# Tiled bias rows for two slots, one tile family per item, and items moved to the end of a step

### What does this kernel compute?

```python
# third block: 1 x 2048 tokens, 16 heads of 64
xn = layer_norm(x, ln_gamma, ln_beta)
q, k, v = heads(xn @ Wq), heads(xn @ Wk), heads(xn @ Wv)
att = einsum('bhid,bhjd->bhij', q, k) / 8 + alibi_bias(S, 16)   # -slope_h * |i - j|
p = softmax(att)
out = einsum('bhij,bhjd->bhid', p, v)
x = x + merge(out) @ Wo
```

### Which lines change?

Each step of two slots now begins with the bias products of both slots and both heads, in four tiles of 32 rows, before the early maxima; the three score products then accumulate onto them. BK is laid out anew for this, with even and odd key tiles in separate row groups. The bias pass waits for the exponentials of both slots before. The diagonal correction is done in 64-row tiles, and the items (projections, maximum rows, denominator, output) in halves of 64 output rows. The item of a step moves from between the two slots' scores to behind the late maxima, on TensorE, ScalarE and VectorE alike. VectorE's part of the denominator is added on GpSimd to its own, as one more addition for each unit, instead of being summed apart and added after the transfer.

The diff, without declarations, loads and the layout of constants:

```diff
@@ -53,7 +53,7 @@
 POS_UNIT = 1024.0
 NDVE = 4
 NRING = 8
-NADD = NT - NDVE - 1
+NADD = NT - NDVE
 PIECES = 8
 AHEAD = 20
 
...
@@ -124,10 +124,10 @@
     for K in range(NS // 2):
         if early_pair(K) is not None:
             order += [("max", early_pair(K), 0), ("max", early_pair(K), 1)]
-        if middle_item(K):
-            order.append(middle_item(K))
         if late_pair(K) is not None:
             order += [("max", late_pair(K), 0), ("max", late_pair(K), 1)]
+        if side_item(K):
+            order.append(side_item(K))
     order += [("den", NU - 1), ("out", NU - 1)]
     return {item: g for g, item in enumerate(order)}
 
...
@@ -183,7 +183,7 @@
         QA, KA, QB = (big[:, 4 * T * i:4 * T * i + 4 * T].rearrange("p (a h t) -> p a h t", a=2, h=2)
                       for i in range(3))
         PS = big[:, :].bitcast(F32).rearrange("p (s h q) -> p s h q", s=NDVE + NRING, h=2)
-        BK = sb("BK", [P, 2, 2, T], F16)
+        BK = sb("BK", [P, 2, 2, NT // 2, P], F16)
         arena = sb("arena", [P, 16384], F32)
         A16 = arena[:, :].bitcast(F16)
 
...
@@ -575,36 +577,42 @@
                     i = 0 if kind == "q" else 1
                     await_bank(pe, g)
                     cols = slice(W0 + 512 * c, W0 + 512 * c + 512)
-                    last = three_parts(bank, (w1_hi[:, n, i, :], w1_lo[:, n, i, :]), (xT_hi[:, cols], xT_lo[:, cols]))
+                    for first, w, xp in ((True, w1_hi, xT_hi), (False, w1_lo, xT_hi), (False, w1_hi, xT_lo)):
+                        for half in HALVES:
+                            last = nc.tensor.matmul(bank[half, :], w[:, n, i, half], xp[:, cols], start=first,
+                                                    stop=xp is xT_lo)
                 elif kind == "v":
                     _, n, c = it_
                     await_bank(pe, g)
                     for j in range(4):
-                        cols = slice(W0 + P * (4 * c + j), W0 + P * (4 * c + j) + P)
-                        last = three_parts(bank[:, P * j:P * j + P], (xT_hi[:, cols], xT_lo[:, cols]),
-                                           (w1_hi[:, n, 2, :], w1_lo[:, n, 2, :]))
+                        t0 = W0 + P * (4 * c + j)
+                        for first, xp, w in ((True, xT_hi, w1_hi), (False, xT_lo, w1_hi), (False, xT_hi, w1_lo)):
+                            for half in HALVES:
+                                last = nc.tensor.matmul(bank[half, P * j:P * j + P],
+                                                        xp[:, t0 + half.start:t0 + half.stop], w[:, n, 2, :],
+                                                        start=first, stop=w is w1_lo)
                 elif kind == "mrow":
                     pe.wait_ge(nm_done, it_[1] + 1)
                     await_bank(pe, g)
-                    last = nc.tensor.matmul(bank[:, 0:P], nmx[:, :], ident[:, :], start=True, stop=True)
+                    for half in HALVES:
+                        last = nc.tensor.matmul(bank[half, 0:P], nmx[:, half], ident[:, :], start=True, stop=True)
                 elif kind == "den":
                     u = it_[1]
                     pe.wait_ge(sum_pool, NADD * (u + 1))
-                    pe.wait_ge(sum_dve, PIECES * (u + 1))
                     await_bank(pe, g)
-                    for i in range(4):
-                        src = accP[:, u % 2, i, :] if i < 2 else accD[:, i - 2, :]
-                        last = nc.tensor.matmul(bank[32 * i:32 * i + 32, :], ones1[:, 0:32], src,
-                                                start=True, stop=True, skip_group_check=True,
-                                                tile_position=(0, 32 * i))
+                    for h in range(2):
+                        last = nc.tensor.matmul(bank[HALVES[h], :], ones1[:, :], accP[:, u % 2, h, :],
+                                                start=True, stop=True)
                 elif kind == "out":
                     u = it_[1]
                     pe.wait_ge(o_done, u + 1)
                     await_bank(pe, g)
-                    last = nc.tensor.matmul(bank, wo1[:, u // NQ, :], o_nrm[:, :], start=True, stop=True)
+                    for half in HALVES:
+                        last = nc.tensor.matmul(bank[half, :], wo1[:, u // NQ, half], o_nrm[:, :],
+                                                start=True, stop=True)
                 last.then_inc(mx_full, 1)
 
-            def scores(s):
+            def biases(s):
 
                 u, J = divmod(s, NT)
                 n, qb = divmod(u, NQ)
...
@@ -614,38 +622,49 @@
                     if qb == 0:
                         await_item(pe, NUMBER[("q", n, 3)])
                         await_item(pe, NUMBER[("v", n, 3)])
-                        pe.wait_ge(ldt[n % 2], 64 * (n // 2 + 1))
+                        pe.wait_ge(ldt[n % 2], 80 * (n // 2 + 1))
                 if s >= 2:
-                    pe.wait_ge(exp_done, s - 1)
+                    pe.wait_ge(exp_done, s)
+                q0 = QW * qb
+                for side in (1, 0):
+                    for odd in range(2):
+                        r = P * min(max(J + odd - TPQ * qb, 0), TPQ)
+                        c0, c1 = ((r, QW), (0, r))[side]
+                        for h in range(2):
+                            row = 64 * odd + 32 * h
+                            if c0 < c1:
+                                nc.tensor.matmul(ps[:, 2 * odd + h, c0:c1], BK[row:row + 32, a, side, J // 2, :],
+                                                 BQ[row:row + 32, q0 + c0:q0 + c1], start=side == 1 or r == 0,
+                                                 stop=False, skip_group_check=True, tile_position=(row, 0))
+
+            def scores(s):
+
+                u, J = divmod(s, NT)
+                n, qb = divmod(u, NQ)
+                a = n % 2
                 key = slice(J * P, J * P + P)
                 q0 = QW * qb
                 qs = slice(q0, q0 + QW)
-                r = min(max(J - TPQ * qb, 0), TPQ)
+                r = J - TPQ * qb
                 on_diag = 0 <= J - TPQ * qb < TPQ
                 S = [ps[:, 2 * (s % 2) + h, :] for h in range(2)]
                 hd = [slice(64 * h, 64 * h + 64) for h in range(2)]
                 for h in range(2):
                     nc.tensor.matmul(S[h], HI[hd[h], a, 1, key], HI[hd[h], a, 0, qs],
-                                     start=True, stop=False, skip_group_check=True)
+                                     start=False, stop=False, skip_group_check=True)
                 for h in range(2):
                     nc.tensor.matmul(S[h], HI[hd[h], a, 1, key], LO[hd[h], a, 0, qs],
                                      start=False, stop=False, skip_group_check=True)
                 for h in range(2):
-                    nc.tensor.matmul(S[h], LO[hd[h], a, 1, key], HI[hd[h], a, 0, qs],
-                                     start=False, stop=False, skip_group_check=True)
-                if r:
-                    for h in range(2):
-                        last = nc.tensor.matmul(S[h][:, 0:r * P], BK[hd[h], a, 1, key], BQ[hd[h], q0:q0 + r * P],
-                                                start=False, stop=r == TPQ, skip_group_check=True)
-                if r < TPQ:
-                    for h in range(2):
-                        last = nc.tensor.matmul(S[h][:, r * P:QW], BK[hd[h], a, 0, key], BQ[hd[h], q0 + r * P:q0 + QW],
-                                                start=False, stop=not on_diag, skip_group_check=True)
+                    last = nc.tensor.matmul(S[h], LO[hd[h], a, 1, key], HI[hd[h], a, 0, qs],
+                                            start=False, stop=not on_diag, skip_group_check=True)
                 if on_diag:
-                    for h in range(2):
-                        for part in range(2):
-                            last = nc.tensor.matmul(S[h][:, r * P:r * P + P], relu_w[:, :], diag[:, a, h, part, :],
-                                                    start=False, stop=part == 1, skip_group_check=True)
+                    for part in range(2):
+                        for half in range(2):
+                            for h in range(2):
+                                last = nc.tensor.matmul(S[h][:, r * P:r * P + P], relu_w[hd[h], half, :],
+                                                        diag[hd[h], a, half, part, :], start=False,
+                                                        stop=part == 1 and half == 1, skip_group_check=True)
                 last.then_inc(qk_done, 1)
 
             def values(s):
...
@@ -670,29 +689,22 @@
             pe.wait_ge(ldw, 32)
             for K in range(NS // 2):
                 s = 2 * K
+                biases(s)
                 if early_pair(K) is not None:
                     maxima(early_pair(K))
                 scores(s)
-                if middle_item(K):
-                    item(middle_item(K))
                 scores(s + 1)
                 if late_pair(K) is not None:
```

(106 more changed lines are left out.)

### Where does the old version spend its time?

The page is one execution under the profiler, slowest core; times in us unless marked ns, Lnnn a source line. Parts: engine busy times, 40 slices in busy tenths (PEclk is TensorE's granted clock), DMA queues, the critical chain, the costliest instruction groups (busy, mean ns, idle before and its releaser), DMA issues.

```text
span 1667.7 us, 29341 instructions
## 1 busy us (share of the span) xinstructions
PE 1479.9 (89%) x10840; PEld 598.2 (36%) x10856; DVE 1273.8 (76%) x3006; ACT 723.4 (43%) x898; POOL 989.2 (59%) x494
## 2 busy tenths in 40 slices
PE   3567643699999999999999999999999999999976
PEld 2566541223333333333333333333333333333324
DVE  7788877687777787778777877787778777777536
ACT  5222223244445444544454445444444454444423
POOL 5466420066666666667666766676667666776660
PEclk9687776699999999999999999999999999999988
DMA  3000000000000000000000000000000000000001
GB/s 95 1 0 0 36 16 0 1 1 7 8 8 16 8 8 8 16 8 14 10 14 8 8 16 8 8 8 16 8 8 8 16 8 9 7 8 8 8 16 31
DMA packets 41084, 19.93 MB, mean 12 GB/s; under 512 B 29872, under 2 KB 35760, under 8 KB 40624
## 3 DMA queue, kind: packets, MB, share of 16 engines
q1 hardware_dynamic: 40960, 18.26, 4.6%
HBM read 16.81 MB, written 1.18 MB: 11 GB/s over the span
## 4 chain that ended last, share of the span: by engine, by line
PE 71%; DVE 12%; ACT 2%; issue 2%; POOL 1%; POOLq 0%; DVEq 0%
PE ps L658 24%; PE ps L564 9%; PE ps L628 7%; PE ps L634 6%; PE ps L631 6%; DVE junk L1074 4%; PE ps L642 3%; PE ps L647 2%; PE ps L638 2%; PE ps L604 2%; DVE arena L1129 2%; PE ps L597 2%; PE ps L416 2%; DVE nmx L1087 1%; PE ps L418 1%
## 5 line engine op out<-in xcount | busy, mean ns | idle before, releaser
L1074 DVE CUSTOM_DVE_ANT_0 junk<-ps,dist 128x512 f16<-128x512 f32 x1024 | 664.0, 686 | 218.6 <-PE ps L564 216.9
L846 ACT ACTIVATE big<-ps 128x1024 f32<-128x1024 f32 x512 | 518.7, 1025 | 652.5 <-PE ps L638 276.8
L1271 POOL TENSOR_TENSOR accP<-accP,big 128x1024 f32<-128x1024 f32 x320 | 754.9, 2359 | 74.6 <-ACT big L846 40.0
L658 PE MATMUL ps<-big,arena 128*64 128x512 f32 x1024 | 494.0, 605 | 0.0
L660 PE MATMUL ps<-big,arena 128*64 128x512 f32 x1024 | 494.0, 605 | 0.0
L1267 POOL TENSOR_TENSOR accP<-big 128x1024 f32<-128x1024 f32 x32 | 75.2, 2351 | 450.1 <-ACT big L846 450.1
L1129 DVE TENSOR_REDUCE arena<-big 128x128 f32<-128x512 f32 x256 | 266.7, 1045 | 0.0
L564 PE MATMUL ps<-arena 64*128 64x512 f16 x1024 | 202.1, 390 | 33.3 <-DVE mx L1074 31.1
L658 PEld LDWEIGHTS ps<-big,arena 128*64 128x64 f32 x1024 | 119.1, 136 | 235.6 <-issue 226.1
L628 PE MATMUL ps<-arena 64*128 64x512 f16 x1024 | 196.9, 381 | 0.0
L634 PE MATMUL ps<-arena 64*128 64x512 f16 x1024 | 194.6, 376 | 0.0
(11 more groups left out here) (180 smaller groups left out, 1766.6 us busy)
## 6 DMA issues: line engine op xcount, KB each, us to landing
rec_b<-rec_row SPq DMA_DIRECT2D x62, 128.0 KB, 3.0
den_c<-den_sb SPq DMA_DIRECT2D x124, 2.0 KB, 2.1
BK<-in_bk SPq DMA_DIRECT2D x16, 104.0 KB
big<-in_w SPq DMA_DIRECT2D x1, 1536.0 KB, 6.3
diag<-in_diag SPq DMA_DIRECT2D x16, 64.0 KB
out<-x SPq DMA_DIRECT2D x4, 256.0 KB, 2.3
dist<-in_dist SPq DMA_DIRECT2D x1, 992.0 KB, 4.9
rec_row<-rec_c SPq DMA_DIRECT2D x62, 2.0 KB, 1.6
```

The costliest lines, as they stand in the source:

```text
L658: nc.tensor.matmul(PV[0:64, :], V1[:, a, J, 0:64], PS[:, place(s), 0, :], start=J == 0, stop=J == NT - 1)
L846: nc.scalar.activation(PS[:, place(s), :, :], ps[:, b:b + 2, :], ACT.Exp).then_inc(exp_done, 1)
L1074: nc.vector.tensor_tensor_reduce(out=junk[:, g % MXB, :], in0=ps[:, 5 + g % MXB, :], in1=dist[:, c0:c0 + 512], scale=1.0, scalar=-3.0e38, ...
L1271: nc.gpsimd.tensor_tensor(accP[:, u % 2, :, :], accP[:, u % 2, :, :], PS[:, place(s), :, :], ALU.add).then_inc(sum_pool, 1)
```

### How fast was the old version?

| what | value |
|---|---|
| time, median of 3 runs | 1669.62 us (1668.28 to 1670.28) |
| the profiled execution | 1669.91 us, span 1667.7 us |
| TensorE busy | 1479.9 us, 89% |
| VectorE busy | 1273.8 us, 76% |
| ScalarE busy | 723.4 us, 43% |
| GpSimd busy | 989.2 us, 59% |
| chain that ended last, by engine | TensorE 71%, VectorE 12% |
| granted clock, 500 to 1600 us | 1.00 |

### What happened to the run time?

| | before | changed |
|---|---|---|
| median | 1668.99 us (1668.28 to 1670.28, 4 runs) | 1642.89 us (1640.32 to 1644.81, 4 runs) |
| span of the profiled execution | 1667.7 us | 1640.1 us |
| pace of units 2 to 25 | 40.62 us a unit | 39.59 us a unit |

A forecast was written before the change was run, and what follows sets the result against it. TensorE was taken to set the pace between 280 and 1600 us. Bias passes (56 us) and shape changes (27 us) save it 83 us; 64 us less 2 us for GpSimd reach the end: 1608 us, 8 in 10 between 1570 and 1642.

The forecast's parts named there:

- four 32-row tiles run side by side: Bias pass: one of two 0.22 us passes a step saved, 56 us; if one after another, near 1750 us (slower: 0.05).
- a change of tile shape costs 0.10 us: TensorE: first matmul after a change takes 0.32 us, the next 0.22; some 265 fewer changes save 27 us.
- 83 us of TensorE's time: TensorE's whole saving: 56 us from bias passes and 27 us from fewer changes of tile shape.
- The step that failed: Query blocks: four steps gain 1.5 us together, steps 3 to 6 0.5 us; 2.0 x 32 = 64 us reach the end.
- 5.28 us for a step: Step of two slots between 280 and 1600 us: head pair of four query blocks read as 169.00 us, TensorE busy 166.63.
- about 5 us: Steps 3 to 6: VectorE's two sum pieces, four maxima and an item take about as long as the step now takes.
- A second step: End of the kernel: GpSimd's added sum ahead of the last denominator costs 2 us of the gain.
- the stricter wait for both exponentials: Before the bias pass: should be met, since the late maxima and values lie between; no cost was charged.

### Why was the prediction wrong: the gain on TensorE was there, VectorE kept more of it?

The forecast was 1608 us, 61 us below the kernel before; it took 1642.89 us, 26 us below.

**The main cause.** The change took nearly as much from TensorE as was forecast, but the end of each unit of eight steps is set by VectorE, which has four row maxima a step and eight pieces of the denominator's sum of 1.05 us each, two in each of steps 3 to 6. In the changed kernel with only these pieces dealt out anew (two in each of steps 2 and 3, one in each of steps 4 to 7; the same work, 1278 us of VectorE in both) the time fell from 1642.9 to 1616.3 us. The waits of the maxima's matmuls for VectorE were 31.1 us before the change, 52.4 us with it and 25.8 us with the pieces dealt out anew. Busy times over the same 24 units (2 to 25), of the kernel before and of the changed kernel:

```profile
core 0: us, PE busy (x) PEld busy (x) DVE busy (x) ACT busy (x) POOL busy (x), PEclk, DMA share, GB/s
410.44:1385.23 974.79, 961.96 (x6626) 325.67 (x6624) 762.05 (x1920) 463.45 (x528) 651.25 (x288) 1.00 0.05 10
...
402.43:1352.49 950.06, 906.97 (x7444) 331.55 (x7440) 769.58 (x1896) 451.01 (x528) 706.41 (x313) 1.00 0.05 10
```

A unit needs 2.29 us less of TensorE (40.08 to 37.79 us), but TensorE's idle time grows from 12.8 to 43.1 us, 1.26 us a unit, and 1.03 us is left. With the pieces dealt out anew the idle time of the same units is 21.6 us.

**Right: four 32-row tiles run side by side.** The forecast gave one bias pass for two slots the time of one pass of two tiles, 0.22 us; one after another they would have taken 0.86. The chain shows 0.33 us for the four, with one change of tile shape in it.

**Right for float16: a change of tile shape costs 0.10 us.** 0.32 us stands beside 0.22 in the chains of both kernels, also from 32-row to 64-row tiles. The change into the float32 value products (L658) costs more, 0.15 us: 0.57 us for the first, 0.42 for the next. From the chain of the kernel before:

```profile
823.14 0.57 PE ps L658
...
823.72 0.42 PE ps L658
...
825.00 0.32 PE ps L564 x2
825.33 0.22 PE ps L628 x2
```

The Trainium skill, TensorEngine Tiling (Array Packing), Key Properties, says: "Mode switching requires drain". By that rule each change costs something whatever the shapes; the traces agree, with 0.10 and 0.15 us.

**Nearly right: 83 us of TensorE's time.** The forecast took 56 us for the bias passes and 27 us for 265 fewer changes of shape. TensorE's busy time fell by 70.5 us. With VectorE's pieces cut to an eighth in both kernels and, in the changed one, the denominator of the kernel before, the pair measured 1650.4 and 1577.7 us, a difference of 73 us.

**The step that failed: what of it reaches the end.** The forecast let the four steps of a unit that TensorE sets gain 1.5 us, and the four full of VectorE's work (3 to 6; the full stretch showed in 4 to 7) 0.5 us. In one unit, followed step by step in both kernels, the first four (0 to 3) gained 1.74 us and the others lost 0.44 us (20.64 to 21.08 us). The reasoning allowed a VectorE-bound step to shrink because TensorE's part in it did; but VectorE was already nearly back to back there (busy for 19.8 of the 20.64 us before the change), and TensorE can run only as far ahead as the ring of three banks. Nor are the gains of the earlier steps kept whole: with the bias rows alone put back, five steps of that unit grew by 0.08 to 0.10 us and step 6, where TensorE waits for VectorE, shrank by 0.34 us. That kernel took 1643.2 us, the same time as with the whole change. Over 24 units the pace fell by 1.03 us a unit, where 2.0 were forecast. Of the 27.6 us by which the span fell, 6.7 us were there at the end of the first unit (368.25 and 361.56 us), 28.7 us came in the next thirty, and 7.8 us went again at the end.

The forecast also read the step wrong. It took 169.00 us for a head pair and so 5.28 us for a step, but that stretch is longer than a pair: four units take 162.2 us in the kernel before (copies of the value bank at 855.97 and 1018.15 us), 5.07 us a step. No term of the sum used it, but against 5.07 us the "about 5 us" that it gave VectorE's full steps left nothing to gain.

**A second step, too small: GpSimd.** The forecast charged 2 us for the added sum, at the last denominator. From the last copy of the value bank but one (at 1540.00 us in the changed kernel, 1575.4 us before) to the end the changed kernel takes 100.1 us and the kernel before 92.3 us, 7.8 us more. Units without maxima are short, GpSimd falls behind, and TensorE meets the denominator before the sum is there. The timeline of the changed kernel:

```profile
1543.63 2.34 POOL L1275 TENSOR_TENSOR accP<-accP,arena 128x1024 f32<-128x1024 f32 x1
1546.02 1.98 PE L604 MATMUL ps<-accP,ones 128*64 128x512 f32 x4 [4.33 <-POOL accP L1275]
1547.78 1.06 PE L677 MATMUL ps<-big,arena 128*64 128x512 f32 x1
```

At the last denominator TensorE waits another 9.15 us, where the kernel before waits 5.4. The idle time has a second price. From 1544.3 to 1551.1 us the granted clock is 0.50 (1.2 GHz), after TensorE has stood idle since 1541.7, and the value products take 1.06 us each where 0.59 is usual; the busy times of that stretch:

```profile
1544.30:1551.10 6.80, 5.08 (x12) 1.24 (x12) 0.00 (x0) 0.59 (x1) 1.67 (x1) 0.50 0.02 2
```

With the old denominator put back the same end of the kernel took 93.2 us, so 6.9 of the 7.8 us go with the added sum.

In the middle of the kernel this limit lies mostly hidden behind VectorE's. With the sum pieces cut to an eighth it held TensorE for 43.0 us in 25 waits, and putting the old denominator back then gave 34 us (1612.0 to 1577.7). Put back alone, with the pieces whole, it cost 8 us (1650.9 us). It returns 13.9 us of work to VectorE, and in 24 units the granted clock stood at 0.50 for 3.4 us five times instead of twice; how much each cost is open.

**Also right, as far as shown:** the stricter wait for both exponentials costs little. It is put down only to weight loads, 52 times, at most 0.8 us each and 41.8 us in all, and to no matmul; with the old bias pass and the old wait together the time was the same. The wait was not tried alone.

What is open: the same dealing out of the sum pieces was not tried on the kernel before, though there even cutting them to an eighth gave only 18 us (1650.4 us). Open too is which share of the 26 us came from the tiled diagonal correction, from the items in halves, and from the place of the items. None was tried alone.

### What carries over to other kernels?

Ask of each step of a loop which engine is back to back in it, not which is busiest on the mean; where a shallow ring ties two engines together, time saved on one is kept only in the steps that it sets, and even that can be handed back in part at the next step that the other sets. Before a tuned TensorE is shortened further, move the other engine's work to steps where it idles: here that was worth as much as the whole change, with no work saved. When one limit is taken away, try the next edit again, for an edit that loses behind one limit (the old denominator, +8 us) can win behind another (-34 us, with the sum pieces cut to an eighth).

### What did the runs show of the hardware?

The row maximum's multiplication of 16 elements a partition on VectorE (L1099) took between 0.17 and 2.3 us. Of its 32 executions in the changed kernel 21 took more than 0.3 us, and each of these ended 0.03 to 0.04 us after an addition of GpSimd. Timelines of the changed kernel, a short case and a long one:

```profile
345.28 4.87 POOL L1286 TENSOR_TENSOR accP<-accP,big 128x1024 f32<-128x1024 f32 x2
347.73 0.17 DVE L1099 TENSOR_TENSOR nmx<-mx,negs 128x16 f32<-128x16 f32 x1
...
424.85 2.35 POOL L1286 TENSOR_TENSOR accP<-accP,big 128x1024 f32<-128x1024 f32 x1
424.94 2.28 DVE L1099 TENSOR_TENSOR nmx<-mx,negs 128x16 f32<-128x16 f32 x1
```

The long one starts 0.09 us after GpSimd's addition and ends at 427.22 us, GpSimd's at 427.20; the short one starts in the gap between two additions. The Trainium skill, SBUF — State Buffer, Who interferes with whom, says that a VectorE instruction with two SBUF inputs contends with a GpSimd instruction that reads SBUF; by that rule this one waits for the rest of a 2.35 us addition, and the trace agrees. On the mean it took 779 ns before and 1062 ns after, and 1052 ns with the bias rows and its old 8 elements put back: when it meets GpSimd's additions made it longer, not its size. It lies in the stretch that VectorE sets. In the unit followed step by step it took 1.00 us before and 1.52 us after, about as much more as that stretch lost (0.44 us).
